# Attention in four stages of pairs, the embedding with tokens in rows, and the second norm split between ScalarE and VectorE

**Profiler page.** The page is one execution under the profiler, slowest core; times in us unless marked ns, Lnnn a source line. Parts: engine busy times, 40 slices in busy tenths (PEclk is TensorE's granted clock), DMA queues, the critical chain, the costliest instruction groups (busy, mean ns, idle before and its releaser), DMA issues. The chain is left out here.

```text
span 774.6 us, 16462 instructions
## 1 busy us (share of the span) xinstructions
PE 592.9 (77%) x6365; PEld 411.5 (53%) x6365; DVE 542.2 (70%) x1610; ACT 331.0 (43%) x737; POOL 242.8 (31%) x237
## 2 busy tenths in 40 slices
PE   3395868577685957379999999667798888757998
PEld 2274647465564745247677777332344444423886
DVE  3768877886879674454688877968888888531443
ACT  2143515334242422267666664112344444453555
POOL 1323322324133231303455566413434443340000
PEclk9688969896988887669999999788989999886999
DMA  6300000000000000100000000000000000000122
GB/s 248 118 1 2 2 0 0 0 0 0 0 0 0 2 1 0 42 1 0 1 1 1 1 1 1 1 2 2 3 2 3 3 3 3 1 1 0 55 82 83
DMA packets 2799, 12.92 MB, mean 17 GB/s; under 512 B 304, under 2 KB 560, under 8 KB 2096
## 3 DMA queue, kind: packets, MB, share of 16 engines
q1 hardware_dynamic: 2736, 12.06, 4.1%
HBM read 7.86 MB, written 4.19 MB: 16 GB/s over the span
## 5 line engine op out<-in xcount | busy, mean ns | idle before, releaser
L238 PE MATMUL banks<-pack,a_xc 128*128 128x128 f32 x128 | 27.0, 363 | 77.7 <-DVE a_xc L541 64.7
L800 PEld LDWEIGHTS banks<-pack,f_mid 128*128 128x128 f32 x512 | 66.8, 192 | 27.3 <-issue 26.4
L790 PE MATMUL banks<-f_hnT,pack 128*128 128x512 f32 x128 | 68.4, 619 | 2.5 <-ACT f_hnT L1021 2.5
L800 PE MATMUL banks<-pack,f_mid 128*128 128x128 f32 x512 | 68.1, 276 | 0.0
L1355 DVE TENSOR_TENSOR f_mid<-banks,XA 128x512 f32<-128x512 f32 x86 | 55.3, 684 | 12.4 <-PE banks L848 11.5
L238 PEld LDWEIGHTS banks<-pack,a_xc 128*128 128x128 f32 x128 | 19.3, 184 | 82.4 <-DVE a_xc L541 69.4
L848 PE MATMUL banks<-f_pT,select 128*128 128x512 bf16 x128 | 45.8, 413 | 22.5 <-DVE f_mid L1355 15.4
L1001 ACT ACTIVATE f_mid<-banks,pack 128x512 f32<-128x512 f32 x64 | 43.8, 685 | 33.7 <-PE banks L790 29.9
L410 ACT ACTIVATE a_xnT<-banks,pack 128x256 f32<-128x256 f32 x32 | 16.3, 560 | 86.7 <-PE banks L238 86.7
L1574 DVE TENSOR_TENSOR H<-XA,Y 128x128 f32<-128x128 f32 x64 | 23.8, 372 | 36.8 <-ACT Y L1541 36.8
L1541 ACT ACTIVATE Y<-banks,r_bias 128x64 f32<-128x64 f32 x128 | 33.3, 311 | 26.4 <-PE banks L1524 25.7
(11 more groups left out here) (236 smaller groups left out, 1486.6 us busy)
## 6 DMA issues: line engine op xcount, KB each, us to landing
XA<-in_x SPq DMA_DIRECT2D x4, 1024.0 KB, 4.9
out<-H SPq DMA_DIRECT2D x7, 512.0 KB, 2.6
pack<-in_pack SPq DMA_DIRECT2D x1, 1547.5 KB, 6.7
pack<-in_pack SPq DMA_DIRECT2D x1, 626.0 KB, 5.6
pack<-in_pack SPq DMA_DIRECT2D x1, 579.0 KB, 3.9
f_select<-in_select SPq DMA_DIRECT2D x1, 512.0 KB, 4.1
out<-H SPq DMA_DIRECT2D x1, 384.0 KB, 2.3
f_dist<-in_dist SPq DMA_DIRECT2D x1, 256.0 KB, 2.8
```

Source lines behind the costliest of these rows:

```text
L238: mm = pe.transpose(dst[:, t * P:t * P + P], src[:, t * P:t * P + P], ident)
L790: pe.matmul(bank(1 + g % 3), w["w1"][:, k * P:k * P + P], half(hnT, q % 2), start=True, stop=True)\
L800: mm = pe.matmul(bank(4 + q % 2)[:, t * D:t * D + D], mid[:, at:at + P], w["w2"][:, k * D:k * D + D], start=(k == 0 and t == 0), stop=(k = ...
```

**Timings so far.**

| | before |
|---|---|
| median of 3 runs | 785.68 us (777.28 to 786.89) |
| the profiled execution's own time | 776.42 us |
| its span in the profile | 774.6 us |
| mean granted TensorE clock | 0.886 |
| TensorE matmul busy | 592.9 us (77%) |
| VectorE busy | 542.2 us (70%) |
| ScalarE busy | 331.0 us (43%) |
| GpSimd busy | 242.8 us (31%) |

**Reference program.**

```python
h = conv2x2_stride2(ln_c(x), pe_w) + pe_b            # 16 tokens of 128 channels per picture
h = ln(h, pe_g, pe_beta)
hn = ln(h, n1_g, n1_b)
q = (hn @ wq)                                        # 8 heads of 16
x_ = ln(conv2x2_stride2(hn, sr_w) + sr_b, sr_g, sr_beta)   # 4 keys per picture
k, v = x_ @ wkv
attn = softmax(q k^T * 16 ** -0.5)
h = h + (attn @ v) @ wp + bp
```

**Change tried.**

- Attention is written out, without a loop, in rounds of four stages: in round i, the norm of x of pair i + 1, the embedding and h's norm of pair i, query, keys and values of pair i - 1, and scores, softmax and projection of pair i - 2.
- The embedding takes the tokens as the stationary side and gives tokens in rows: ScalarE copies the turned x into a buffer with zeros between, and each tile takes two matmuls of 128 columns. The transposes back are gone. The weights are centred once, ahead, so that h has mean zero; its variance is a square on ScalarE and a reduction on VectorE; the gain and the root are applied in one pass, and the shift on GpSimd.
- The norm of x is centred and scaled on GpSimd; its root is a logarithm and an exponential on ScalarE with one Newton step on VectorE.
- The second norm's first quad goes to ScalarE and its second to VectorE.
- Tokens are stored in another order (ORDER), which the transposed buffers and the recurrence's reads follow (PLACE).
- x is loaded in pieces of one, one, two and four pairs, where it was four loads of two pairs each.

```diff
+
+ORDER = np.array([4 * (2 * ky + dy) + 2 * kx + dx for ky in range(2) for kx in range(2) for dy in range(2) for dx in range(2)])
+PLACE = np.argsort(ORDER).tolist()
...
+def attention_phase(core, w, d, packs, ones, banks, XA, H2):
...
+        def stages(i):
+            return [p if 0 <= p < PAIR else None for p in (i + 1, i, i - 1, i - 2)]
...
+                def embed(p):
+                    if p == 0:
+                        pe.wait_ge(s["pe_set"], 1)
+                    if p:
+                        pe.wait_ge(s["h_gained"], 2 * p)
+                    for l in range(2):
+                        pe.wait_ge(s["xm_kept"], 2 * (2 * p + l + 1))
+                        for t in range(T):
+                            for dy in range(2):
+                                at = l * N2 + dy * W + t * P
+                                mm = pe.matmul(bank(l)[:, t * D:t * D + D], xm[:, at:at + P], w["pew"][:, dy * D:dy * D + D],
+                                               start=(dy == 0), stop=(dy == 1))
+                        mm.then_inc(s["conv_done"], 1)
...
+                for i in range(-1, PAIR + 2):
+                    e, f, b, c = stages(i)
+                    if f is not None:
+                        turn_x(f)
+                    if c is not None:
+                        score(c)
+                    if b is not None:
+                        turn_hn(b)
+                    if f is not None:
+                        embed(f)
+                    if b is not None:
+                        reduce_rows(b)
+                    if c is not None:
+                        turn_p(c)
+                    if b is not None:
+                        query(b)
+                    if c is not None:
+                        average(c, f)
+                    if b is not None:
+                        turn_sr(b)
+                    if c is not None:
+                        turn_a(c)
+                    if b is not None:
+                        keys_and_values(b)
+                        spread_values(b, 0)
+                    if c is not None:
+                        project(c)
+                    if b is not None:
+                        spread_values(b, 1)
...
+                def guess_x(p):
+                    act.wait_ge(s["x_nv"], p + 1)
+                    act.activation(xln[:, :], xnv[:, :], ACT.Ln, scale=-2.0).then_inc(s["x_ln"], 1)
+                    act.wait_ge(s["x_ln"], p + 1)
+                    act.activation(xguess[:, :], xln[:, :], ACT.Exp, scale=-0.5).then_inc(s["x_guess"], 1)
+                def keep_x(p):
+                    if p == 0:
+                        act.wait_ge(s["zeros_set"], 1)
+                    for l in range(2):
+                        act.wait_ge(s["x_turned"], 2 * p + l + 1)
+                        act.wait_ge(s["conv_done"], max(2 * p - 1 + l, 0))
+                        for k in range(2):
+                            r = slice(64 * k, 64 * k + 64)
+                            act.activation(xm[r, l * N2:(l + 1) * N2].rearrange("p (a x dy k) -> p a dy x k", x=2, dy=2, k=2)[:, :, :, :, k],
+                                           bank(4 + l)[r, :].rearrange("p (a dy x) -> p a dy x", dy=2, x=2),
+                                           ACT.Copy, bias=1.0).then_inc(s["xm_kept"], 1)
+                def norm_n(p):
+                    act.wait_ge(s["n_moved"], p + 1)
+                    act.wait_ge(s["hn_turned"], 2 * p)
+                    for k in range(T):
+                        last = act.activation(hn[:, k * D:k * D + D], residual(p)[:, k * D:k * D + D], ACT.Identity,
+                                              scale=nr[:, k:k + 1], bias=nsh[:, k:k + 1])
+                    last.then_inc(s["n_normed"], 1)
...
+                for i in range(-1, PAIR + 2):
+                    e, f, b, c = stages(i)
+                    if f is not None:
+                        keep_x(f)
+                    if b is not None:
+                        keep_hn(b)
+                    if c is not None:
+                        exponent(c)
+                    if e is not None:
+                        square_x(e)
+                    if f is not None:
+                        square_h(f)
+                    if b is not None:
+                        keep_q(b)
+                    if c is not None:
+                        keep_p(c)
+                    if c is not None:
+                        keep_a(c)
+                    if b is not None:
+                        keep_sr(b)
+                        keep_keys_and_values(b)
+                    if c is not None:
+                        keep_aT(c)
+                    if e is not None:
+                        guess_x(e)
+                    if b is not None:
+                        spread_keys(b)
+                    if f is not None:
+                        norm_n(f)
...
+                def center_x(p):
+                    pool.wait_ge(s["x_mean"], p + 1)
+                    pool.wait_ge(s["x_turned"], 2 * p)
+                    for l in range(2):
+                        pool.tensor_tensor(groups(half(xc, l)), groups(half(rows(XA, p), l)), widen(xmean[:, l * G:(l + 1) * G], 2, C),
+                                           ALU.subtract).then_inc(s["x_centered"], 1)
+                def scale_x(p):
+                    pool.wait_ge(s["x_rstd"], 3 * (p + 1))
+                    pool.wait_ge(s["x_squared"], p + 1)
+                    for l in range(2):
+                        pool.tensor_tensor(groups(half(xc, l)), groups(half(xc, l)), widen(xr[:, l * G:(l + 1) * G], 2, C),
+                                           ALU.mult).then_inc(s["x_normed"], 1)
...
+                for i in range(-1, PAIR + 2):
+                    e, f, b, c = stages(i)
+                    if e is not None:
+                        center_x(e)
+                    if b is not None:
+                        add_bias(b)
+                        power("sr", sr, sv, b)
+                    if f is not None:
+                        power("h", hr, hv, f)
+                        add_beta(f)
+                    if e is not None:
+                        scale_x(e)
+                    if b is not None:
+                        spread_keys(b)
+                    if f is not None:
+                        power("n", nr, nv, f)
...
+                def rstd_x(p):
+                    dve.wait_ge(s["x_guess"], p + 1)
+                    dve.wait_ge(s["x_normed"], 2 * p)
+                    newton(dve, xr[:, :], xguess[:, :], xnv[:, :], xa[:, :], xb[:, :], s["x_rstd"], p)
+                def variance_h(p):
+                    for l in range(2):
+                        dve.wait_ge(s["h_squared"], 2 * p + l + 1)
+                        dve.tensor_reduce(hs[:, l * T:l * T + T], tiles(half(hsq, l)), AX.X, ALU.add).then_inc(s["h_sqsummed"], 1)
+                    dve.wait_ge(s["h_sqsummed"], 2 * p + 2)
+                    dve.wait_ge(s["h_rstd"], p)
+                    dve.tensor_scalar(hv[:, :], hs[:, :], 1.0 / D, 1e-5, ALU.mult, ALU.add).then_inc(s["h_var"], 1)
+                def gain_h(p):
+                    dve.wait_ge(s["h_rstd"], p + 1)
+                    if p >= 3:
+                        dve.wait_ge(s["h2_done"], 2 * (p - 2))
+                    for l in range(2):
+                        dve.wait_ge(s["h_squared"], 2 * p + l + 1)
+                        for t in range(T):
+                            k = l * T + t
+                            last = dve.scalar_tensor_tensor(out=residual(p)[:, k * D:k * D + D], in0=bank(l)[:, t * D:t * D + D],
+                                                            scalar=hr[:, k:k + 1], in1=w["pe_g"][:, :], op0=ALU.mult, op1=ALU.mult)
+                        last.then_inc(s["h_gained"], 1)
...
+                def norm_n(p):
+                    dve.wait_ge(s["hn_turned"], 2 * p)
+                    for k in range(T, 2 * T):
+                        last = dve.tensor_scalar(hn[:, k * D:k * D + D], residual(p)[:, k * D:k * D + D],
+                                                 nmv[:, 2 * k:2 * k + 1], nr[:, k:k + 1], ALU.subtract, ALU.mult)
+                    last.then_inc(s["n_normed_d"], 1)
+                def shift_n(p):
+                    dve.wait_ge(s["n_rstd"], p + 1)
+                    dve.wait_ge(s["n_normed"], p)
+                    dve.scalar_tensor_tensor(out=nsh[:, :], in0=nmv[:, :].rearrange("p (t k) -> p t k", k=2)[:, :, 0], scalar=-1.0,
+                                             in1=nr[:, :], op0=ALU.mult, op1=ALU.mult).then_inc(s["n_moved"], 1)
...
+                for i in range(-1, PAIR + 2):
+                    e, f, b, c = stages(i)
+                    if b is not None:
+                        shift_n(b)
+                        norm_n(b)
+                    if e is not None:
+                        sum_x(e)
+                    if c is not None:
+                        shift_scores(c)
+                        weigh_keys(c)
```

(194 more changed lines are left out.)

555 lines of the change are left out of this document (192 added, 363 removed).

**Estimate beforehand.** Attention was taken as bound by VectorE's work plus waits in one chain; filling 60 to 65 us, five rounds at 28.5 = 142 and draining 50 gave 255 instead of 317, so about 722 us for the kernel, range 700 to 752.

**Effect.** The edit saved 4.3% of the run time.

The changed kernel takes 745.08 us (744.35 to 745.80) against 781.48 us for the kernel before: ratio 0.957, 95% interval 0.951 to 0.963, so 36.4 us less; 722 was forecast, 745 lies in the range. The profiled execution took 744.89 us (span 743.1 us). The kernel before took 776.77 and 777.28 us in two of its four executions and 785.68 and 786.89 us in the other two; its profile is of one of 776.42 us, so the profiles lie 31.5 us apart and the medians 36.4.

What follows compares the result with a forecast made beforehand.

Steps and rivals of the forecast that it cites:

- Only attention gains: Whole kernel: only the attention part, ending near 317 us of the 775, can gain; the rest keeps its instructions.
- The pace before is VectorE's work plus waits in a chain: Attention before: a pair every 35.5 us, set by VectorE's 28 us of work plus waits within one chain.
- the 6.9 us that the change takes from VectorE: Attention, per pair: second norm's half 1.6 us, one pass of h 2.2, centring x 1.4, small root operations 1.7.
- VectorE keeps about 21.5 us a pair, ScalarE and GpSimd stay under 20: Attention, per pair: VectorE keeps some 21.5 of 28.4 us; ScalarE and GpSimd get more, but under 20 us.
- the feared way to a slower kernel: Attention: GpSimd's wide additions delay the norm, the chain holds rounds at 35 us; kernel 790 us; chance of slower 0.04.
- 28.5 us a round: Attention's full rounds after the change: 28.5 us each, with VectorE taken to be 75% busy.
- the share of 75%: Attention's rounds: VectorE taken as 75% busy, since a chain inside a round and each queue's order stay.
- 60 to 65 us to fill, 142 for five full rounds, 50 to drain: 255 us: Attention: loading and three filling rounds, five full rounds at 28.5 us, three draining rounds; ends at 255 instead of 317.
- 722 us, with 700 to 752 for a round of 25 to 32 us: Whole kernel: about 722 us, from 777 to 787 before; range 700 to 752 for rounds of 25 to 32 us.
- the 62 us: Attention: the forecast gain, its end at 255 us instead of 317.

Runs made afterwards that it cites:

- the two-stage kernel with two edits that leave work out: Kernel before, x centred on GpSimd, some root, h and second-norm work left out, TensorE turning the embedding's copy without awaiting that norm: 750.79 us against 776.12.
- the kernel with VectorE relieved: Kernel before, x centred on GpSimd; two Newton steps, h's gain and shift and three second-norm tiles left out: 784.95 us against 784.83, ratio 1.005.

**Why the prediction was right in direction and range, and short in size.**

**The main cause.** Attention's round (one pair of quads) fell from 35.9 to 30.5 us because TensorE no longer stands waiting for VectorE's last norm inside one pair, 6.5 us a round; with four stages it has other pairs' work there, and its longest wait in a round is 3.9 us, behind the residual add. Its idle time per round fell from 9.5 to 7.5 us and its busy time from 26.4 to 23.0, of which about 1.2 us are the eight transposes that are gone; the rest goes with the granted clock, which rose from 0.86 to 0.94 of 2.4 GHz. That the clock has such a price is seen in the kernel before alone, whose rounds with the same matmuls keep TensorE busy for 25.0 us at 0.90 and for 27.7 us at 0.82.

VectorE's work beside that chain was not the cause. With 4.9 us of it a round taken away, the two-stage kernel took 785.0 us against 784.8. With TensorE's wait for the second norm taken away and nothing else it took 757.7 us against 777.0, a round 34.1 us. With both taken away it took 750.8 us, but its round stopped at 34.0 us, where TensorE waited 5.6 us for the norm of the keys and then ran at half clock.

That the way from 34.0 to 30.5 us is the work of the four stages is argued, not shown: the embedding in rows and the split second norm came with them, and no run has the one without the other. Four stages and all of VectorE's old work were not run together either; with 1.3 us of it put back (both halves of the second norm on VectorE) the steady rounds stayed at 29.1 to 30.6 us.

**Only attention gains: right.** It gave 29.0 us of the 31.5 by which the two profiles differ; what follows took 457.6 us before and 455.1 after.

**The pace before is VectorE's work plus waits in a chain: half right.** The waits were there, 6.5 us a round before the tokens are turned. The sum of VectorE's work was not the pace: with 4.9 us of it left out TensorE's wait stayed at 6.1 us and the time at 785 us, and VectorE's idle time grew from 7.2 to 13.5 us a round. The forecast took the 6.9 us that the change takes from VectorE as gain; most of it lay where VectorE would have waited.

**VectorE keeps about 21.5 us a pair, ScalarE and GpSimd stay under 20: right.** Measured 20.1, 17.1 and 14.4 us. Slow additions on GpSimd, the feared way to a slower kernel, did not hold the round.

**28.5 us a round: 2 us too few.** The step that failed is the share of 75% for which VectorE was taken to be busy: it was busy for 66%. 6.5 us of its 10.4 us idle time is one wait, for an exponential placed behind a copy in ScalarE's queue. With the exponential moved ahead of that copy, three of four full rounds took 27.6 us at a clock of 1.00. The Trainium skill, "TensorE: Matmul & The Clock Gate", says in the table at its head that the queues of ScalarE and VectorE are strictly first in, first out; the trace agrees, as the gain of h had its root at 175.6 us and ran at 181.6, behind that wait.

**60 to 65 us to fill, 142 for five full rounds, 50 to drain: 255 us; measured 65.6, 155.5 and 66.9: 288.** The filling was right. The full rounds were 13 us longer (the first took 33.4, the others 30.5). The largest error is the drain, 17 us, a term that was put at 50 with nothing worked out for it: with few pairs left the chain of one pair lies bare, rounds of about 27, 20 and 20 us. In the last, VectorE waits 10.2 us for the projection and the granted clock is 0.67.

**722 us, with 700 to 752 for a round of 25 to 32 us.** 36.4 of the 62 us came, and the drain and the full rounds account for 30 of the 33 us by which attention ended later than forecast. Of the 36.4 us about 5 are owed to the kernel before, whose median is 781.5 us and whose profiled execution took 776.4. That 745 lies in the range is in part luck: the forecast's own sum, five full rounds, gives about 740 us for rounds of 32 us and 732 for the 30.5 that were measured, and the remaining 13 are mostly the drain, for which the range had no term.

**What to carry to other kernels.**

Ask of the busiest engine whether its work or its hand-overs set the round: find which engine stands idle before its hand-over, and take work off the busy one only if the hand-over then comes sooner. When stages are added, price the drain from the chain of one item, and look through each in-order queue for a small operation that is ready early and stands behind a late one; here one such operation was worth 3 us in three of four full rounds. More stages have to earn what they cost to fill and drain: with eight pairs, the two-stage kernel with two edits that leave work out had a round of 34.0 us against 30.5 and took only 5.7 us longer.

**What the runs showed of the hardware.**

The same matmuls take longer at a lower granted clock, and a round shows by how much. In the kernel before, TensorE was busy for 25.0 us in a round at 0.90 and for 27.7 us in the next at 0.82; the query of a pair took 1.98 us at full clock and, in the kernel with VectorE relieved, 3.78 us at half. The Trainium skill, "TensorE: Matmul & The Clock Gate", Part 1, says that the gated state is the default and that activity releases it; the traces agree, with 0.50 granted behind idle stretches of 6 to 7 us and 1.00 through whole rounds of the kernel with the exponential moved, whose gaps are under 2 us. One round of that kernel with such gaps ran at 0.89 all the same.

A clock lost late undoes a gain: with the exponential moved, three of four full rounds gained 3 us each and one draining round lost 7.6 us at a clock of 0.63. Of its four executions three took 739.4 to 741.4 us at mean clocks of 0.896 to 0.898, and one 731.4 us at 0.913. The kernel before ran from 774.2 us at 0.881 to 787.2 us at 0.856.

ScalarE's copy of 64 rows by 512 took 1.13 us with its output spread and 0.59 us in plain runs. The Trainium skill, "SBUF — State Buffer", in its note on lines of 16 bytes, says that an access that crosses into a new line pays; the trace agrees, as in the spread copy each output fell into another such line than the one before. No run tried another spacing.
